# Plain fp32 gates in the first four pairs, rows copied by ScalarE, and a limit on how far GpSimd fetches ahead

## The chip, the cores and the metric

The kernel runs on one core of a Trainium2 chip. Its engines are TensorE (PE, with PEld for the loads of stationary operands), VectorE (DVE), ScalarE (ACT), GpSimd (POOL) and SyncE (SP). The metric is the device time of one execution in microseconds, lower being better.

## The reference

A conditional channel mix, then a mixture of experts with a shared expert, added to x. Cut to what matters:

```python
y = einsum('bct,bcd->bdt', x, weights[conditions])          # 32 samples of 32x256, weights 32x32 each
probs = softmax(xt @ w_router); top_w, top_i = top_k(probs, 4)   # xt: 1024 tokens x 256, 16 experts
top_w = top_w / sum(top_w)
g = silu(xt @ we1[e]) * (xt @ we3[e]) * cw[:, e]            # expert e, hidden size 128
moe_out = sum over e of g @ we2[e]
shared = silu(xt @ ws1) * (xt @ ws3) @ ws2                  # hidden size 512
x + shared / 5 + moe_out * 4 / 5
```

There are T = 1024 tokens of D = 256 values (x is 32 x 32 x 256), each sent to TOP_K = 4 of E = 16 experts. All is fp32.

## The kernel before

**Routing.** After the channel mix the tokens stand in SBUF as y, and their rows go to HBM as y_of. TensorE makes the logits, VectorE picks four experts per token and computes each choice's place in a list of 4096 choices sorted by expert. `choices` (32 small products of 0/1 matrices) inverts that list: token_i says which token stands at each place. The sorted list is 32 tiles of 128 rows. GpSimd fetches tile j from y_of with an indirect DMA into xs[:, j, :].

**Items and pairs.** An item is a tile and one expert that has rows in it: 47 items (32 + 16 - 1), handled two at a time in 24 pairs. Which tile and expert an item has is computed on the chip (`item_rows`), so tiles and experts are addressed by registers. SyncE loads two tile numbers and copies the rows of both items by DMA into xt (a ring of three pairs): `copy_pair`, lines 366 to 376.

**The pair loop** (lines 900 to 952 on TensorE) is a pipeline of three stages. In round i TensorE turns the rows of pair i (four transposes, L903), turns the gated values of pair i - 2 (two, L913), makes gate and up products of pair i - 1 (L927) and down products of pair i - 2 (L945). ScalarE copies turned rows from PSUM (L526) and turned gated values (L522), and applies silu (L530). VectorE makes the gated product (L745) and merges down products into the result tile, masked by row (L759). The order in each engine's queue is that of the code.

**Precision.** A product of fp32 precision is made of three products in a reduced form (fp32r): high by high, high by low and low by high. Every operand is therefore split: ScalarE writes the high part (`high`, L453), VectorE the low part (`low`, L577; L740 for rows; L735 for gated values). The weights come as 20 units (four shared quarters, 16 experts), each with gate, up and down weights, 768 columns. There are nine places for raw units, so SyncE waits for `low(n - 9)` before it loads unit n. Pair 0's gate and up products wait for 15 split units (`dve_lo`).

**Shared expert.** It has eight steps (four quarters by two halves of the tokens). Steps 0 to 3 run ahead of the pair loop, steps 4 to 7 at its end.

**Results.** When enough merges are made, GpSimd scatters each result tile to its places in HBM (L426). SyncE then reads back four results per token (L391), VectorE adds them with the weights top_w (`combine`, L326), and for three token tiles TensorE does it (L968). The output follows.

## Time and profile before

| | before |
|---|---|
| timed runs, median of 3 | 180.61 us |
| lowest, highest | 178.33, 182.55 us |
| the profiled execution's own time | 176.21 us |
| its span | 174.4 us |
| PE busy | 135.7 us |
| DVE busy | 121.9 us |
| ACT busy | 76.4 us |
| POOL busy | 67.7 us |
| mean granted clock of TensorE | 0.948 |

The span is the profiled part from first to last instruction. Busy times overlap, so they don't add up to it. The granted clock is a share of TensorE's full clock; a value near 0.5 is its lower level. A stage's limit is read from what TensorE waits for in it.

### The profile page before, as it was taken

The page shows a single profiled execution, that of the slowest core. Times are in us where ns is not written, and L with a number is a line of the kernel's source. Part 1 is how long each engine was busy: PE and PEld are TensorE (multiplying, and loading weights), DVE is VectorE, ACT ScalarE, POOL GpSimd, SP SyncE. Part 2 cuts the span into 40 slices and gives each one's busy share as a digit, 9 for nine tenths or more (in the row PEclk, how much of TensorE's full clock was granted, in tenths as well). Part 3 has the DMA queues.
Part 4 walks back from the last instruction along what each step waited for, and adds up shares of the span by engine and source line. Part 5 has one row for each costly group of instructions (what it writes and reads, how often), then busy time and mean ns, then how long its engine had stood idle before and what let it go on. Part 6 is the DMA issues. An engine that isn't in the chain of part 4 may idle for free.

```text
span 174.4 us, 3102 instructions
## 1 busy us (share of the span) xinstructions
PE 135.7 (78%) x903; PEld 118.1 (68%) x903; DVE 121.9 (70%) x286; ACT 76.4 (44%) x168; POOL 67.7 (39%) x79
## 2 busy tenths in 40 slices
PE   5956979389852068829979999699999989697940
PEld 2416658178742058729969999699999968586930
DVE  3204689697889838853868886888787762677992
ACT  3004857945276055624674667455454311422000
POOL 1500000000677877777700064666676663100000
PEclk9999999978999557996999999999999999999998
DMA  3545889700299976698651244354543121289633
GB/s 84 198 115 130 243 254 332 218 0 0 76 261 327 317 234 160 170 287 241 200 173 62 67 177 181 107 199 180 190 186 142 70 114 60 54 284 396 265 111 130
DMA packets 29952, 30.50 MB, mean 175 GB/s; under 512 B 4688, under 2 KB 26832, under 8 KB 29936
## 3 DMA queue, kind: packets, MB, share of 16 engines
q1 hardware_dynamic: 22976, 19.41, 34.3%
q0 software_dynamic: 3120, 8.52, 14.8%
q10 hardware_dynamic: 3840, 2.38, 4.5%
q8 instruction: 8, 0.13, 0.3%
q14 instruction: 8, 0.07, 0.1%
HBM read 17.58 MB, written 6.42 MB: 138 GB/s over the span
## 4 chain that ended last, share of the span: by engine, by line
PE 49%; DVE 19%; DMA 9%; SPq 6%; ACT 6%; issue 6%; ACTq 2%; DVEq 1%
PE up_ps L927 17%; PE down_ps L945 9%; PE gate_ps L903 5%; PE gate_ps L854 5%; DVE acc L326 4%; DMA w_raw<-store_t 4%; PE up_ps L854 3%; DVE w_lo L577 3%; PE down_ps L869 3%; SPq L355 3%; PE down_ps L913 2%; DMA g<-in_L_cond_weights,cond_idx 2%; ACT g_hi L494 2%; DVE store_t L759 2%; DVE acc L722 2%
## 5 line engine op out<-in xcount | busy, mean ns | idle before, releaser
L419 POOL DMA_INDIRECT store_t<-y_of,token_i x32 | 33.7, 1052 | 47.0 <-DVE token_i L692 37.5
L426 POOL DMA_INDIRECT result<-store_t,back_i x32 | 31.1, 971 | 30.4 <-DVE store_t L759 25.9
L759 DVE SCALAR_TENSOR_TENSOR store_t<-down_ps,valid,store_t 128x256 f32 x47 | 22.7, 484 | 9.1 <-DVE store_t L759 5.2
L903 PE MATMUL gate_ps<-ident,w_raw 128*128 128x128 f32 x94 | 15.8, 294 | 11.6 <-DMA w_raw<-store_t 11.6
L522 ACT ACTIVATE g_hi<-down_ps 128x256 fp32r<-128x256 f32 (+1 forms) x24 | 9.1, 378 | 25.4 <-PE down_ps L913 25.4
L903 PEld LDWEIGHTS gate_ps<-ident,w_raw 128*128 128x128 f32 x94 | 11.8, 152 | 12.3 <-issue 8.5
L945 PE MATMUL down_ps<-w_hi,g_hi 128*128 x47 | 13.9, 297 | 5.0 <-DVE g_lo L735 4.9
L869 PE MATMUL down_ps<-w_hi,g_hi 128*128 128x256 f32 x32 | 9.5, 298 | 8.5 <-DVE g_lo L600 8.5
L577 DVE TENSOR_TENSOR w_lo<-w_raw,w_hi 128x768 fp32r<-128x768 f32 x10 | 9.4, 952 | 9.6 <-ACT w_hi L453 9.5
L530 ACT ACTIVATE sil<-up_ps 128x256 f32<-128x256 f32 (+1 forms) x24 | 9.1, 379 | 14.8 <-PE up_ps L927 14.8
L927 PE MATMUL up_ps<-w_hi,g_hi 128*128 x48 | 15.2, 317 | 0.0
L927 PE MATMUL up_ps<-w_hi,x_hi 128*128 x46 | 14.3, 312 | 0.0
L927 PE MATMUL up_ps<-w_lo,g_hi 128*128 x48 | 14.1, 293 | 0.0
L927 PE MATMUL up_ps<-w_hi,g_lo 128*128 x48 | 14.1, 293 | 0.0
L745 DVE TENSOR_TENSOR g<-sil,up_ps 128x256 f32<-128x256 f32 (+1 forms) x24 | 9.9, 413 | 5.8 <-ACT sil L530 5.8
L735 DVE TENSOR_TENSOR g_lo<-down_ps,g_hi 128x256 fp32r<-128x256 f32 (+1 forms) x24 | 9.8, 409 | 5.3 <-ACT g_hi L522 5.3
L513 ACT ACTIVATE store_t<-part 128x256 f32<-128x256 f32 x32 | 11.5, 407 | 4.2 <-DVE w_lo L577 4.2
L945 PE MATMUL down_ps<-w_lo,g_hi 128*128 x47 | 13.3, 282 | 0.0
L945 PE MATMUL down_ps<-w_hi,g_lo 128*128 x47 | 13.2, 281 | 0.0
L927 PE MATMUL up_ps<-w_hi,x_lo 128*128 x46 | 13.2, 287 | 0.0
L945 PEld LDWEIGHTS down_ps<-w_hi,g_hi 128*128 128x128 f32 x47 | 8.9, 189 | 6.4 <-issue 6.2
L927 PE MATMUL up_ps<-w_lo,x_hi 128*128 x46 | 13.2, 287 | 0.0
(160 smaller groups left out, 367.9 us busy)
## 6 DMA issues: line engine op xcount, KB each, us to landing
w_raw<-store_t SPq DMA_DIRECT2D x48, 128.0 KB
w_lo<-result SPq DMA_DIRECT2D x8, 512.0 KB, 7.5
store_t<-in_L_ffn_we SPq DMA_DIRECT2D x30, 128.0 KB, 3.4
w_raw<-in_L_ffn_we SPq DMA_DIRECT2D x18, 128.0 KB, 3.4
w_raw<-in_L_ffn_ws SPq DMA_DIRECT2D x12, 128.0 KB, 2.6
acc<-in_x SPq DMA_DIRECT2D x2, 512.0 KB, 4.5
y_of<-store_t ACTq DMA_DIRECT2D x1, 1024.0 KB, 7.4
out<-acc ACTq DMA_DIRECT2D x8, 128.0 KB, 1.8
```

The lines of the kernel that those rows point to most:

```text
L419: pool.indirect_dma_start(xs[:, j, :], None, y_of, bass.IndirectOffsetOnAxis(ap=token_i[:, j:j + 1], axis=0),).then_inc(tile_in[j % TT], 16)
L426: pool.indirect_dma_start(result, bass.IndirectOffsetOnAxis(ap=back_i[:, j:j + 1], axis=0), merged[:, j, :], None,).then_inc(result_out[j ...
L513: act.activation(merged[:, j, :], part[:, 0:1].to_broadcast((P, D)), ACT.Copy, scale=0.0).then_inc(t_zero, 1)
L577: dve.tensor_tensor(low_of(n), raw(n), high_of(n).bitcast(F32), ALU.subtract).then_inc(dve_lo, 1)
L735: dve.tensor_tensor(tg[1][:, b, 0:m, :], gt_ps[b][:, 0:m, :], tg[0][:, b, 0:m, :].bitcast(F32), ALU.subtract).then_inc(t_g_lo, 1)
L745: dve.tensor_tensor(t_gated[:, b, 0:m, :], t_sil[:, b, 0:m, :], gu_ps[b][:, 0:m, H:2 * H], ALU.mult).then_inc(t_g, 1)
L759: dve.scalar_tensor_tensor(out=into, in0=out_ps[n % 2][:, h, :], scalar=valid[:, it:it + 1], in1=into, op0=ALU.mult, op1=ALU.add).then_inc ...
L854: last = pe.matmul(ps[h][:, :], w13(a, m, kd), b[:, kd, h * HALF:(h + 1) * HALF], start=(n == 0), stop=(n == 3 * KD - 1))
L869: last = pe.matmul(down_ps[h][j][:, i * D:(i + 1) * D], a[:, h, c:c + P], w2(b), start=(s % STEPS < 2 and m == 0 and i == 0), stop=(s % ST ...
L903: last = pe.transpose(xt_ps[b][:, h, k * P:(k + 1) * P], xt[:, r, h, k * P:(k + 1) * P], ident[:, :])
L927: last = pe.matmul(gu_ps[b][:, h, :], tx[a][b][:, h, k * P:(k + 1) * P], of(w, experts[h], k * 2 * H, (k + 1) * 2 * H), start=(m == 0), st ...
L945: last = pe.matmul(out_ps[b][:, h, :], tg[a][:, b, h, :], of(w, experts[2 + h], 2 * KD * H, WC), start=(m == 0), stop=(m == 2))
```

## The change

- The first four pairs (`PLAIN = 4`) take gate and up weights as they came from HBM and rows as turned, in plain fp32: one product in place of three. From pair 4 on, the split form stays.
- All down products, of pairs and of the shared expert, are plain fp32. Down weights are not split; they come in four large loads (w_2) behind the others. A unit is 512 columns, and there are 13 raw places and three in xt for units 0, 1 and 15, so no load of experts 0 to 13 waits for VectorE.
- ScalarE copies the pairs' rows from xs to xt, reading at a register's address. SyncE no longer does.
- GpSimd fetches tile j (j from 10 on) only when (j - 8) // 2 pairs have been turned.
- Result tiles are cleared two at a time, the first eight by ScalarE ahead of the loop, the others by VectorE in rounds 4 to 15.
- Ahead of the loop: the logits come out as 32 small products with tokens on partitions, without a turn; the row comparisons are 32 small operations in place of four large ones; the token list stands ahead of the item rows on VectorE, and weights are computed in round 10.
- At the end: of the eight token tiles, ScalarE scales four and VectorE adds them in pairs, VectorE combines two and TensorE two; SyncE issues the output.
- Loads of gate and up weights and of router weights read two neighbouring rows per partition (1 KB), and tokens are numbered accordingly.

The core of the diff (empty lines left out):

```diff
-    RAW_PLACE = [2, 3, 4, 5, 6, 7, 0, 1, 8]
...
+    LEAD = 8
...
+    HI_ROWS = [15, 2, 3]
+    HI_G = [[4, 5], [6, 7], [8, 9], []]
+    LO_FRONT = [15, 2, 3, 4, 5, 6, 7, 8]
...
-    PE_TILES = [5, 6, 7]
-    BACK_ORDER = [0, 1, 5, 2, 6, 3, 7, 4]
...
+    PE_TILES = [6, 7]
     LATE_ITEM = {UNITS - LATE + i: T // P * (TOP_K - LATE + i) for i in range(LATE)}
-    assert C * C == T and NSH == RAW and NSH == 2 * FRONT and E % RAW == 0 and H == P and D == 2 * H and HALF == 512 and TH == 4 and TK == TILES
...
+                    sp.wait_ge(dve_lo, turn[n - (UNITS - 2) + FRONT] + 1)
+                for m in range(2):
+                    dst = raw_at[n].rearrange("p (m k h) -> p m k h", m=2, k=KD)[:, m, :, :]
+                    sp.dma_start(dst, sources[m]).then_inc(w_in[n], 16)
...
+            sp.dma_start(w_2[:, E:E + FRONT, :], ws2[0:FRONT * H].rearrange("(s h) d -> h s d", h=H)).then_inc(w_2_in, 16)
+            load(UNITS - LATE)
+            for n in range(2, UNITS - LATE):
...
-            def copy_pair(n):
-                registers = [sp.alloc_register(f"tile{n}_{i}") for i in range(2)]
-                sp.load(registers, item_t_i[0:1, 2 * n:2 * n + 2])
-                tiles = [sp.snap(r, donate=True, min_val=0, max_val=TILES - 1) for r in registers]
...
-                    sp.wait_ge(dve_lo, UNITS - 1)
-                    for u in range(UNITS, UNITS + NSH - FRONT):
-                        load(u)
+            for q in range(4):
+                e = slice(q * E // 4, (q + 1) * E // 4)
+                sp.dma_start(w_2[:, e, :], we2[e].rearrange("e h d -> h e d")).then_inc(w_2_in, 16)
+            for n in range(UNITS - 2, E + NSH):
+                load(n)
+            sp.wait_ge(dve_lo, turn[FRONT + 4] + 1)
+            sp.dma_start(raw[:, 4, :].rearrange("p (s d) -> p s d", d=D), ws2[FRONT * H:NSH * H].rearrange("(s h) d -> h s d", h=H)).then_inc(w_2_late, 16)
...
+                if j == E // 2:
+                    pool.wait_ge(items_out, 1)
+                if j >= LEAD + 2:
+                    pool.wait_ge(t_turned, (j - LEAD) // 2)
                 pool.indirect_dma_start(
...
-            def shared_high(s):
-                h = s % 2
-                act.wait_ge(g_done, s + 1)
-                if s >= 2:
-                    act.wait_ge(down_done, s - 1)
-                act.activation(g_hi[:, h, :], g[:, h, :], ACT.Copy).then_inc(g_hi_done, 1)
...
-                shared_high(s)
...
-            def zero(j):
-                act.activation(merged[:, j, :], part[:, 0:1].to_broadcast((P, D)), ACT.Copy, scale=0.0).then_inc(t_zero, 1)
-            act.wait_ge(zeroed, 2)
-            act.wait_ge(dve_lo, UNITS - LATE)
-            zero(0)
...
+                    act.wait_ge(t_turned, n - RING + 1)
...
+                for i in range(halves(n)):
+                    j = 2 * n + i
+                    if j < TILES:
+                        act.wait_ge(tile_in[j % TT], 16 * (j // TT + 1))
+                    act.activation(xt[:, n % RING, i, :], xs[:, bass.ds(tiles[j], 1), :].rearrange("p a d -> p (a d)"), ACT.Copy).then_inc(xt_out, 1)
+            copy_pair(0)
+            for n in HI_BEHIND[-1]:
+                high(n)
...
-                    act.activation(tg[0][:, b, 0:m, :], gt_ps[b][:, 0:m, :], ACT.Copy).then_inc(t_g_hi, 1)
+                    act.activation(gt[:, b, 0:m, :], gt_ps[b][:, 0:m, :], ACT.Copy).then_inc(t_g_out, 1)
...
+                    act.activation((x_hi[:, b, :, :] if n >= PLAIN else x_f[b])[:, 0:m, :], xt_ps[b][:, 0:m, :], ACT.Copy).then_inc(t_x_hi, 1)
...
-                for j in range(2 * i + 1, min(2 * i + 3, TILES)):
-                    if j == 12:
-                        act.wait_ge(dve_lo, UNITS)
-                    zero(j)
-                if i in SPLIT:
...
+                if i + 1 < PAIRS:
+                    copy_pair(i + 1)
+                for n in HI_BEHIND.get(i, []):
+                    high(n)
...
+            def weigh(t):
+                act.wait_ge(back[t], 16)
+                for k in range(TOP_K):
+                    act.activation(back_in[t][:, k, :], back_in[t][:, k, :], ACT.Copy, scale=top_w[:, t, k:k + 1]).then_inc(weighted, 1)
...
+                    dve.wait_ge(down_done, 3 if s == 3 else s - 1)
...
-            item_bounds()
-            gated_low(0)
+            gated(0)
             rows_hot(1)
             rows_hot(2)
+            gated(1)
             rows_hot(3)
-            gated(1)
+            gated(2)
+            item_bounds()
+            dve.wait_ge(inverted, 1)
+            chain(dve.tensor_copy(token_f[:, :], dest_ps[:, 1, :]))
+            dve.scalar_tensor_tensor(out=token_i[:, :], in0=dest_ps[:, 0, :], scalar=float(TT), in1=token_f[:, :],
+                                     op0=ALU.mult, op1=ALU.add).then_inc(token_done, 1)
...
+            low(LO_FRONT[1])
+            low(LO_FRONT[2])
+            gated(3)
+            for n in LO_FRONT[3:]:
                 low(n)
...
-            def down(s):
+            def down(s, halves=range(2)):
                 h, u = s % 2, shared_unit(s // 2)
-                pe.wait_ge(g_hi_done, s + 1)
-                pe.wait_ge(g_lo_done, s + 1)
-                if s == 1:
-                    pe.wait_ge(back_done, 1)
...
+                pe.wait_ge(g_done, s + 1)
...
+                for j in halves:
...
-                        for m, (a, b) in enumerate([(g_hi, high_of(u)), (g_hi, low_of(u)), (g_lo, high_of(u))]):
-                            last = pe.matmul(down_ps[h][j][:, i * D:(i + 1) * D], a[:, h, c:c + P], w2(b),
-                                             start=(s % STEPS < 2 and m == 0 and i == 0), stop=(s % STEPS >= 2 and m == 2), skip_group_check=True)
-                last.then_inc(down_done, 1)
+                        last = pe.matmul(down_ps[h][j][:, i * D:(i + 1) * D], g[:, h, c:c + P], w2_shared(s // 2),
+                                         start=(s in (0, 1, STEPS, STEPS + 1) and i == 0), stop=(s in (STEPS - 2, STEPS - 1, LAST_STEP - 2, LAST_STEP - 1)),
...
-                if s == 1:
-                    down(0)
+            pe.wait_ge(w_2_in, 16)
+            down(0)
+            pe.wait_ge(dve_lo, 2)
+            gate_up(2, 0)
+            gate_up(2, 1)
+            down(1, [0])
             choices()
             gate_up(3, 0)
             gate_up(3, 1)
-            down(1)
+            item_rows()
             down(2)
-            pe.wait_ge(g_done, STEPS - 1)
-            item_rows()
-            down(STEPS - 1)
+            pe.wait_ge(back_done, 1)
+            pe.wait_ge(items_done, 4)
+            down(1, [1])
+            down(3)
...
-                    pe.wait_ge(xt_in[r], (n // RING) * 32 + 32)
+                    pe.wait_ge(xt_out, min(2 * n + 2, ITEMS))
...
-                    pe.wait_ge(t_x_lo, n + 1)
                     if n == 0:
-                        pe.wait_ge(dve_lo, UNITS - LATE)
+                        for u in range(FRONT, UNITS - LATE):
+                            pe.wait_ge(w_in[u], 32)
+                    if n < PLAIN:
+                        pe.wait_ge(t_x_hi, n + 1)
+                    else:
+                        pe.wait_ge(t_x_lo, n - PLAIN + 1)
+                    if n == PLAIN:
+                        pe.wait_ge(dve_lo, turn[UNITS - LATE - 1] + 1)
...
+                        if n < PLAIN:
+                            for k in range(KD):
+                                last = pe.matmul(gu_ps[b][:, h, :], x_f[b][:, h, k * P:(k + 1) * P], pair_of(raw, experts[h], k),
+                                                 start=(k == 0), stop=(k == KD - 1))
+                            continue
...
-                    pe.wait_ge(t_g_lo, n + 1)
+                        gate_up(STEPS, 0)
+                    pe.wait_ge(t_g_out, n + 1)
...
-                        for m, (a, w) in enumerate([(0, w_hi), (1, w_hi), (0, w_lo)]):
-                            last = pe.matmul(out_ps[b][:, h, :], tg[a][:, b, h, :], of(w, experts[2 + h], 2 * KD * H, WC),
-                                             start=(m == 0), stop=(m == 2))
+                        last = pe.matmul(out_ps[b][:, h, :], gt[:, b, h, :], w2_of(experts[2 + h]), start=True, stop=True)
...
-                    if n == PAIRS - 2:
-                        pe.wait_ge(dve_lo, UNITS + 1)
-                        gate_up(STEPS, 0)
-                        gate_up(STEPS, 1)
+            gate_up(STEPS, 1)
+            gate_up(STEPS + 1, 0)
```

What stands in ScalarE's queue for one round of the loop. Before; g_hi and x_hi at L526 are the high parts of the turned rows, store_t at L513 are the cleared result tiles:

```order
L522 ACTIVATE g_hi<-down_ps01 128x256
L526 ACTIVATE x_hi<-gate_ps1 128x512
L530 ACTIVATE sil<-up_ps0 128x256
L513 ACTIVATE store_t<-part 128x256 x2
L522 ACTIVATE g_hi<-down_ps00 128x256
```

After, one round from pair 4 on; store_t here are the fetched rows, xt what TensorE turns next:

```order
L524 ACTIVATE gt<-down_ps01 128x256
L528 ACTIVATE x_hi<-gate_ps1 128x512
L532 ACTIVATE sil<-up_ps0 128x256
L511 ISA
L511 ACTIVATE xt<-store_t 128x256
L511 ISA
L511 ACTIVATE xt<-store_t 128x256
```

Two clearings of 256 columns have made room for two copies of 256 columns, at the same place behind silu; each copy takes its address from a register.

TensorE's queue at the end of one round and the start of the next. Before, six down products, then the transposes:

```order
L945 MATMUL down_ps<-w_hi,g_hi 128x256
L945 MATMUL down_ps<-w_hi,g_lo 128x256
L945 REGISTER_ALU
L945 MATMUL down_ps<-w_lo,g_hi 128x256
L903 MATMUL gate_ps<-ident,w_raw 128x128 x4
L892 TENSOR_LOAD item_e_i
L913 MATMUL down_ps<-ident,g 128x128 x2
L927 ISA
L927 MATMUL up_ps<-w_hi,g_hi 128x256
```

After, in the first rounds (w_raw before and xt now hold the pair's rows, raw the unsplit weights):

```order
L986 MATMUL down_ps<-w,gt 128x256
L986 ISA
L986 MATMUL down_ps<-w,gt 128x256
L935 MATMUL gate_ps<-ident,xt 128x128 x4
L923 TENSOR_LOAD item_e_i
L945 MATMUL down_ps<-ident,g 128x128 x2
L964 ISA
L964 MATMUL up_ps<-raw,sil 128x256
```

The order of the four kinds of work in a round is the same; the down products are two in place of six.

VectorE's queue ahead of the loop, around the token list (L692 before, L689 now). Before:

```order
L672 TENSOR_TENSOR store_t<-count_r,row_f 128x1024 x3
L593 TENSOR_TENSOR g<-sil,up_ps 128x512
L653 TENSOR_SCALAR ended<-end_i,part 128x16
...
L692 CAST token_i<-token_f 128x32
L693 SCALAR_TENSOR_TENSOR back_i<-token_f,down_ps 128x32
L600 TENSOR_TENSOR g_lo<-g,g_hi 128x512
```

After:

```order
L677 TENSOR_SCALAR store_t<-store_t 128x128 x8
L604 TENSOR_TENSOR g<-sil,up_ps 128x512
L677 TENSOR_SCALAR store_t<-store_t 128x128 x16
L604 TENSOR_TENSOR g<-sil,up_ps 128x512
L677 TENSOR_SCALAR store_t<-store_t 128x128 x8
L604 TENSOR_TENSOR g<-sil,up_ps 128x512
...
L689 SCALAR_TENSOR_TENSOR token_i<-down_ps,store_t 128x32
```

The gated products of steps 0, 1 and 2 now stand between the comparisons, and the item rows have moved behind the token list.

## Rows read from the trace of the kernel before

**Rows 1.** The page, part 1: busy time, share and instructions of each engine.

```profile
PE 135.7 (78%) x903; PEld 118.1 (68%) x903; DVE 121.9 (70%) x286; ACT 76.4 (44%) x168; POOL 67.7 (39%) x79
```

**Rows 2.** Stage windows: us, busy of PE, PEld, DVE, ACT, POOL, granted clock, DMA share, GB/s.

```profile
43.70:63.60 19.90, 8.58 (x53) 7.04 (x51) 15.32 (x24) 8.00 (x12) 15.44 (x13) 0.84 0.80 246
63.60:79.50 15.90, 11.44 (x70) 10.31 (x71) 11.15 (x20) 8.00 (x20) 11.94 (x14) 0.82 0.72 210
79.50:143.00 63.50, 59.74 (x491) 58.25 (x490) 48.90 (x105) 33.83 (x87) 34.47 (x36) 0.99 0.43 151
...
147.90:174.40 26.50, 17.72 (x100) 15.07 (x98) 19.43 (x45) 4.21 (x7) 0.97 (x1) 0.98 0.57 204
```

**Rows 3.** Chain that ended last, in order of time: start us, us, what.

```profile
57.24 0.68 SPq L368
...
64.68 2.84 PE up_ps L927 x12
...
74.75 3.56 DMA w_raw<-store_t
```

**Rows 4.** The same chain, one round of the pair loop.

```profile
94.98 0.71 PE down_ps L945 x6
95.69 0.44 PE gate_ps L903 x4
96.12 0.22 PE down_ps L913 x2
96.34 1.47 PE up_ps L927 x12
```

**Rows 5.** Timeline, ahead of the pairs: start us, us, engine, line, tiles.

```profile
30.10 0.17 DVE L639 CAST row_f<-row_i 128x32 f32<-128x32 int32 x1
...
41.49 1.54 PE L837 MATMUL down_ps<-store_t 128*128 128x96 bf16 x32
...
43.51 0.18 DVE L692 CAST token_i<-token_f 128x32 int32<-128x32 f32 x1
```

**Rows 6.** Timeline of VectorE, 148 to 175 us: twelve products of 128x128.

```profile
151.79 2.44 DVE L769 TENSOR_SCALAR store_t<-ident,top_w 128x128 f32<-128x128 f32 x12
```

**Rows 7.** Timeline of GpSimd: fetches 1, 4 and the idle time before them.

```profile
44.50 1.65 POOL L419 DMA_INDIRECT store_t<-y_of,token_i  x1 [37.55 <-DVE token_i L692]
...
49.23 1.43 POOL L419 DMA_INDIRECT store_t<-y_of,token_i  x1 [0.30 <-issue]
```

**Rows 8.** Timeline of ScalarE in a steady round.

```profile
113.62 0.38 ACT L530 ACTIVATE sil<-up_ps 128x256 f32<-128x256 f32 x1 [0.56 <-PE up_ps L927]
113.91 0.71 ACT L513 ACTIVATE store_t<-part 128x256 f32<-128x256 f32 x2
...
115.28 0.59 ACT L526 ACTIVATE x_hi<-gate_ps 128x512 fp32r<-128x512 f32 x1
```

**Rows 9.** DMA issues by line: count, median us to landing.

```profile
store_t<-y_of,token_i POOLq DMA_INDIRECT x32, 4.0
```

**Rows 10.** The chain once more: plain products of 256 columns, two records each.

```profile
20.18 0.86 PE down_ps L810 x4
```

**Rows 11.** Timeline of VectorE: two merges of one pair.

```profile
114.45 0.48 DVE L759 SCALAR_TENSOR_TENSOR store_t<-down_ps,valid,store_t 128x256 f32 x1
115.15 0.48 DVE L759 SCALAR_TENSOR_TENSOR store_t<-down_ps,valid,store_t 128x256 f32 x1 [0.21 <-DVE store_t L759]
```

**Rows 12.** A second answer by windows: one round, columns as in rows 2.

```profile
94.98:97.78 2.80, 2.80 (x26) 2.78 (x26) 2.35 (x6) 1.86 (x5) 0.00 (x0) 1.00 0.29 99
```

**Rows 13.** Line 391, the reads back: durations in ns, first and last start, landing.

```profile
L391 SPq DMA_DIRECT2D w_lo<-result x8: 320/434/1416, 151.1 to 155.9; - x8
...
DMA to landing us min/median/max: 4.3/7.5/9.7
```

**Rows 14.** Timeline of VectorE after the last merge, its last two groups.

```profile
160.80 5.96 DVE L326 SCALAR_TENSOR_TENSOR acc<-w_lo,top_w,acc 128x256 f32<-128x256 f32 x12
...
170.05 1.29 DVE L722 SCALAR_TENSOR_TENSOR acc<-down_ps,acc 128x512 f32<-128x512 f32 x2
```

More of the change, by code:

```diff
@@ L245, in adaln_ffn @@
         tile_in = [sem(f"tile_in{r}") for r in range(TT)]
-        xt_in = [sem(f"xt_in{r}") for r in range(RING)]
+        xt_out = sem("xt_out")
+        t_cleared = sem("t_cleared")
         t_turned = sem("t_turned")
@@ L746, in _ @@
                 if i < 2:
-                    add_shared(i, STEPS - 1 + i)
-                if i in SPLIT:
-                    low(SPLIT[i])
+                    add_shared(i, STEPS // 2 * (i + 1))
+                for n in SPLIT.get(i, []):
+                    low(n)
+                if i == 10:
+                    weights()
+                if ZEROED <= i < TILES // 2:
+                    dve.wait_ge(xt_out, 2 * i + 2)
+                    dve.memset(merged[:, 2 * i:2 * i + 2, :], 0.0).then_inc(t_cleared, 1)
+                if i % 6 == 1 and (first := 2 * (i - 1)) < ITEMS_UP:
+                    registers = [dve.alloc_register(f"merge{first + n}") for n in range(12)]
+                    dve.wait_ge(items_done, 4)
+                    dve.load(registers, item_t_i[0:1, first:first + 12])
+                    tiles += [dve.snap(r, donate=True, min_val=0, max_val=TILES - 1) for r in registers]
                 if (n := pair_at(i, 2)) is not None:
@@ L811, in token_rows @@
                 last.then_inc(row_done, 1)
[L813 to L819 removed]
+            for j in range(4):
                 token_rows(j)
```

454 lines of the change are left out of this document (220 added, 234 removed).

## The prediction

> **What bounds the kernel now.** The page comes first: TensorE is busy 135.7 of 174.4 us [rows 1]. No engine is near the whole span, so the question is which stage lets TensorE wait. The stage windows answer it [rows 2]. From 43.7 to 63.6 us it is busy 8.58 of 19.9 us, from 63.6 to 79.5 us 11.44 of 15.9 us and at a granted clock of 0.82, from 79.5 to 143 us 59.74 of 63.5 us, and after the last merge (147.9 us) 17.72 of 26.5 us. The first two and the last are where a change can find time. Between them the kernel is TensorE's own pace plus a few holes.
>
> What fills the first two windows is read in the chain of waits in order of time [rows 3]: SyncE loads tile numbers into registers (0.68 us at 57.24) and then issues the copies of a pair's rows; the first gate and up products start only at 64.68, and at 74.75 such a copy is waited for again, for 3.56 us, because the loads of the last shared weights stand ahead of it in SyncE's queue. These loads are late in turn because a buffer of raw weights comes free only when VectorE has made its low part.
>
> In the steady part the pieces of one round follow each other from 94.98 to 97.81, 2.83 us [rows 4]: six down products 0.71, four transposes 0.44, two transposes 0.22, twelve gate and up products 1.47 (I take 1.43, which the sum of 2.80 for a round leaves them). So a round is TensorE's sum. The third window's 3.8 us without a product [rows 2] are holes in a few rounds.
>
> **The change, part by part.** Every step is placed on the clock of the profiled execution.
>
> *Ahead of the pairs.* I give nothing for the logits' new form (32 small products in place of eight wide ones and eight transposes), and leave the start of the ranks where it is. In the profile the 32 small products that make the token list start at 41.49 and take 1.54 [rows 5], behind down products that wait for a high and a low part. After, those wait for the gated product alone. VectorE has it after one group of eight row comparisons: the nearest row is a 128x128 product with a scalar, 2.44 us for twelve, 0.203 each [rows 6], so from 30.3, where the row numbers are made [rows 5], 30.3 + 1.6 + 0.7 = 32.6. Four plain products cost 1.72 (below), step 2's 12 products of 512 columns cost 2.8 (the columns of 24 of those in rows 4), half of step 1's down products 0.86, the 32 small products 1.5: in all 39.5, and the token list stood at 43.69 in the profile [rows 5]. VectorE has step 2's product and seven small operations first, so I take 40.6, 3.1 us earlier. GpSimd's first fetch moves from 44.50 to about 41.3 [rows 7]. Then in VectorE's queue stand the rest of the token list's work and thirteen small operations for the items (together 2.7), one low part, five small operations on item numbers (0.9), two low parts and the last gated product (0.7 each): 40.6 + 2.7 + 0.7 + 0.9 + 1.4 + 0.7 = 47.0. TensorE's last down products (1.72) end at 48.8 and the first transposes follow.
>
> The first gate and up products then need: transposes 0.44, ScalarE's copy of the turned rows 0.59 [rows 8], rows of pair 1 copied, and four transposes. Pair 1 needs tile 3, issued 4.7 us after the first fetch in the profile's rhythm [rows 7] and landing 4.0 us after issue [rows 9]: 50.0. Two copies and the transposes give 51.3. In the profile it was 64.68. **First term: minus 13.4 us.** It rests on two removals: four pairs use raw weights, so the wait for fifteen split units goes, and SyncE's copies go. What is late next is weights from HBM: 16 units of 256 KB, 2.1 MB of the down weights and 0.26 MB shared, 6.5 MB between 14.5 and 48.8 us, is 191 GB/s, beside 1 MB of rows written and the first fetches; the window at 43.7 shows 246 GB/s [rows 2], so it is covered, not by much. If it is not, each MB costs 4 us.
>
> *Plain products.* Each plain product has two records in the trace: four records took 0.86 us [rows 10], so 0.43 us for one of 256 columns. Three reduced ones took 0.71 / 2 = 0.355 [rows 4]. So the plain form is dearer by 0.075 per product of TensorE's time; what it saves is a split of the gated values per pair on ScalarE and VectorE (128x256, some 0.4 each) that no round waits for now. The Trainium skill speaks against it too: "FP8 and Floating Point Precision", TensorE Precision Notes, has true fp32 as four passes through the array, so four against three, and by four times the 0.119 us of one reduced product it would be 0.475; the round would be 0.09 longer than by the row. The row is taken. Per pair the down products go from 0.71 to 0.86, and in the first four pairs the gate and up products from 1.43 to 1.72.
>
> *Rows copied by ScalarE.* This is the term that decides the loop. In ScalarE's queue a pair's copies stand behind the silu of the pair two before, and that silu waits for the gate and up products; TensorE's next transposes wait for both copies. In the profile the same place holds two clearings of the same size, whose end nobody waited for: silu starts at 113.62, the two clearings are over at 114.62 [rows 8]. So copies end 1.03 us after the gate and up products, and transposes can start at 1.11 (0.08 for the signal). TensorE's down products end at 0.86, so it waits 0.25. A round is 1.43 + 1.11 + 0.44 + 0.22 = 3.20, in the first four 3.49. A copy that reads at a register's address is not shown on ScalarE. Bounds: 0.30 from start to start, as the clearings; 0.69, as VectorE's merges, which do address by register and also wait for each other (114.45 to 115.15) [rows 11]. I take the first, since the copies are not chained. Three times in the loop ScalarE also loads twelve registers there, by SyncE's 0.68 us [rows 3], of which I take 0.55 as not overlapped: 1.65.
>
> VectorE is busy 2.35 us in a round of 2.80 [rows 12]. The change takes away the low part of the gated values (about 0.4) and adds a clearing of 512 elements (about 0.5): 2.5 in 3.2. In four late rounds a split weight adds 0.7, which makes 3.2; what it delays is needed a whole round later. Covered; without that cover it would be up to 0.7 in each of four rounds.
>
> *GpSimd.* The lead limit holds tile 10 until pair 0 is turned, and tile 31 until pair 10 is. The rhythm of the profile, 1.58 us per tile over the first three [rows 7], reaches these tiles later or within a microsecond, and their pairs come five rounds (16 us) after. Cost nothing. The scatters start after 16 merges and keep up with them, as in the profile.
>
> *Loop.* From the first gate and up products: 4 x 3.49 + 19 x 3.20 + 1.65 = 76.4; then the last half pair, the down products, the gate product of step 4 that stands ahead of the last down product, and the merge: 0.72 + 0.86 + 0.11 + 1.4 + 0.43 + 0.6 = 4.1. Sum 80.5, so the last merge ends at 131.8. In the profile it was 147.9 - 64.68 = 83.2. **Second term: minus 2.7.** The holes go (of the 83.2 us, 24 rounds of 2.80 explain 67 and the end of the loop 4, so about 12 are holes), and the longer rounds give most of it back.
>
> *Tail.* In the profile the reads back are issued 3.2 us after the last merge, over 4.8 us, and land 4.3 us after issue at the least [rows 13], and VectorE adds twelve pieces in 5.96 and ends at 171.34, 3.06 before the end [rows 14]. After: reads from 135.0; first data 4.3 later; ScalarE scales sixteen pieces at 0.30; VectorE's first joined addition (1.22 + 0.7 + 0.7, by 1.29 for two of 512 elements [rows 14]) ends at 144.5, the last gated product 145.2, then 2.0, 0.7, 2.6, 0.7, 2.0, 0.7 and 0.7: 154.6. TensorE needs 5 x 1.4 + 2 x 1.4 + 16 x 0.43 + 3.4 from 131.2, about 151.3, so VectorE ends last. With 3.1 for the output: 157.7. **Third term: 25.9 against 26.5, minus 0.6.**
>
> **Sum.** 174.4 - 13.4 - 2.7 - 0.6 = 157.7 us of span. The profiled execution took 176.21 for a span of 174.4, so 159.5. The three timed runs have a median of 180.61, from 178.33 to 182.55, all above the profiled one, by 2.5% at the median. I name 161 for the median of the changed kernel, between 159.5 and 163.5.
>
> **Rivals.** *A, the copies are hidden.* If silu and copies end within the down products' 0.86, rounds are 2.95 and 3.24: 23 x 0.25 less, 5.8 us, 155. The clearings' 1.00 us from the silu's start speaks against it. Chance 0.15.
> *B, the copies cost what register-addressed merges cost.* Then they end at 0.3 + 0.2 + 0.69 + 0.41 = 1.6, a round is 3.74: 0.54 x 23 = 12.4 more, 173, still 2 to 4% faster. For it: the only register-addressed rows I have. Against: their 0.21 idle is a wait on each other. Chance 0.15.
> *C, slower: the fetches bind.* The pairs start 13 us earlier and GpSimd only 3. Pair n waits for tile 2n + 1. At 1.58 us per tile a pair's two tiles take 3.2 us, a round. If VectorE's denser work, or the wait for turned pairs, takes GpSimd to 2.0, sixteen rounds are 4.0, 13 us more, near 174; from 2.4 us per tile on, the kernel is slower by over 2%. For it: the first fetch alone took 1.65 [rows 7]. Against: the second and third together took 3.1, and the lead gives each tile sixteen microseconds. Chance 0.09, a third of it on each side.
> *D, TensorE's clock drops.* In the profile it was 0.82 where TensorE sat idle for microseconds, 0.99 from 79.5 on with 6% idle [rows 2]. Waits of 0.25 in 3.2 are 8%. Not taken as a case of its own.
>
> **Numbers.** Forecast 0.61, A 0.15, B 0.15, C 0.09. The forecast's own range is 155 to 166. Range for 8 in 10: from 150 (A with weights and logits earlier by 4) to 173 (B). About 2% is what a measurement of this kernel can tell from no change. Faster by over 2%: 0.91; within: 0.05 (C's middle and the end of B); slower: 0.04 (C).
>
> **What would show it.** First gate and up products near 51 us. TensorE's transposes waiting for ScalarE's row copies, about 0.25 us in every round, and rounds of 3.2. Plain products of 256 columns at 0.43. SyncE's queue free of copies. Last merge near 132, and VectorE the last engine before the output. It is wrong if the transposes wait for DMA (C), if rounds are 2.95 (A) or 3.7 (B), or if the weights of unit 14 land after 50 us.

## The result, and the profile after

The changed kernel takes 169.87 us at the median of ten runs (167.65 to 174.4), the kernel before 180.62 (176.32 to 183.04): a ratio of 0.952, 95% interval 0.939 to 0.965. Executions of either kernel fall into a faster and a slower state; ratios here compare fast runs with fast runs, medians are over all runs. The changed kernel is faster, by 4.8% in the ratio with an interval of 3.5 to 6.1%, where the forecast of 161 stood for 10.9%. Its profiled execution took 168.0 us for a span of 166.0; the prediction had added up 159.5 and 157.7.

The page of the changed kernel, part 1 and TensorE's clock over 40 slices, against [rows 1]:

```profile
PE 142.2 (86%) x816; PEld 114.8 (69%) x816; DVE 103.7 (62%) x273; ACT 82.3 (50%) x201; POOL 65.1 (39%) x79
...
PEclk9998799999999999999999999999999999999995
```

TensorE is busy 86% of the span, against 78%. That alone doesn't tell where the time went; the stages do.

Three stages by windows (us, busy of PE, PEld, DVE, ACT, POOL, granted clock, DMA share, GB/s), cut where [rows 2] was: from the token list to the first gate and up products, from there to the last merge, and the tail.

```profile
42.79:54.91 12.12, 8.59 (x40) 6.23 (x39) 10.92 (x32) 4.72 (x11) 8.91 (x9) 1.00 0.29 87
54.91:140.03 85.12, 77.52 (x503) 65.28 (x504) 55.73 (x118) 48.02 (x129) 51.44 (x55) 1.00 0.29 98
...
140.03:166.00 25.97, 19.53 (x88) 16.05 (x86) 14.06 (x22) 8.28 (x19) 1.90 (x2) 0.92 0.58 218
```

| from, to | before | predicted | after |
|---|---|---|---|
| start to first gate and up products | 64.68 | 51.3 | 54.91 |
| these to the last merge | 83.2 | 80.5 | 85.1 |
| last merge to the end | 26.5 | 25.9 | 26.0 |
| span | 174.4 | 157.7 | 166.0 |

The start gained 9.8 us, not 13.4, and the loop, from which 2.7 were to be gained, lost 1.9. The tail is as forecast. Of the 8.3 us by which the span is longer than forecast, 3.6 lie in the start and 4.6 in the loop. The waits of the changed kernel (us in total, times, longest) name the place in the loop:

```profile
PEld gate_ps L935 <- ACT xt L511: 17.9, 23, 1.6
...
PE gate_ps L935 <- ACT xt L511: 8.9, 22, 1.4
...
POOL store_t L405 <- PE gate_ps L935: 8.1, 6, 1.9
```

TensorE's transposes wait for ScalarE's copies in 22 rounds, as the prediction said. What it missed is how long the round around this wait is. The chain that ended last, over one round (its last piece is cut by the window's end):

```profile
101.10 0.66 PE gate_ps L935 x4
101.76 0.22 PE down_ps L945 x2
101.98 1.45 PE up_ps L970 x12
...
103.44 0.02 ACT sil L532
...
103.72 0.05 ACT xt L511
...
104.03 0.41 ACT xt L511
...
104.49 0.33 PE gate_ps L935
```

No engine works through the whole round: it is a loop of latencies that passes from TensorE to ScalarE and back, from transposes (101.10) to transposes (104.49), 3.39 us. The four transposes take 0.66, the two behind them 0.22, twelve products 1.45, and from their end to the next transposes SiLU and two copies take 1.07. In [rows 4] the four transposes took 0.44.

ScalarE's timeline shows the same from its side, and at 113.62 one of three rounds in which twelve registers are loaded:

```profile
103.44 0.38 ACT L532 ACTIVATE sil<-up_ps 128x256 f32<-128x256 f32 x1 [0.56 <-PE up_ps L970]
103.72 0.71 ACT L511 ACTIVATE xt<-store_t 128x256 f32 x2
...
106.84 0.38 ACT L532 ACTIVATE sil<-up_ps 128x256 f32<-128x256 f32 x1 [0.56 <-PE up_ps L970]
...
113.62 0.38 ACT L532 ACTIVATE sil<-up_ps 128x256 f32<-128x256 f32 x1 [0.56 <-PE up_ps L970]
114.55 0.72 ACT L511 ACTIVATE xt<-store_t 128x256 f32 x2 [0.55 <-issue]
```

Between SiLU's start and the copies' start lie 0.28 us in the first of these rounds and 0.93 in the one with the load. The copies themselves keep the clearings' pace of [rows 8], 0.71 for two, so the register's address made them no longer.

In the chain of the front, the channel mix runs on TensorE (15.16 to 20.6), then the logits:

```profile
15.16 2.08 PE gate_ps L823 x8
17.23 1.51 PE up_ps L823 x8
...
20.63 3.48 PE down_ps L834 x32
...
54.91 2.00 PE up_ps L964 x8
...
70.01 1.46 PE up_ps L970 x12
```

### The profile page after: what moved, and what is told of

Its sections match the earlier page's. It is cut to its first block, busy times and chain, and to the rows that moved or that the text cites. A ratio compares the mean times of both kernels' runs of the same rounds, so it can differ in the third digit from the quotient of the medians.

```text
span 166.0 us, 2810 instructions
## 1 busy us (share of the span) xinstructions
PE 142.2 (86%) x816; PEld 114.8 (69%) x816; DVE 103.7 (62%) x273; ACT 82.3 (50%) x201; POOL 65.1 (39%) x79
## 4 chain that ended last, share of the span: by engine, by line
PE 46%; DVE 16%; ACT 12%; DMA 10%; issue 7%; ACTq 4%; POOL 2%; DVEq 0%; POOLq 0%; SPq 0%
PE up_ps L970 17%; PE gate_ps L935 9%; ACT xt L511 8%; PE up_ps L964 4%; PE down_ps L945 3%; PE down_ps L893 3%; POOL result L412 2%; DMA g<-in_L_cond_weights,cond_idx 2%; DMA raw<-result 2%; PE down_ps L834 2%; DVE acc L789 2%; DVE w_lo L588 2%; PE gate_ps L823 2%; ACT raw L546 2%; DMA store_t<-cond_of 2%
## 5 line engine op out<-in xcount | busy, mean ns | idle before, releaser
L986 PE MATMUL down_ps<-w,gt 128*128 x94 | 24.3, 380 | 0.0
L935 PE MATMUL gate_ps<-ident,xt 128*128 128x128 f32 x94 | 15.5, 287 | 8.9 <-ACT xt L511 8.9
L935 PEld LDWEIGHTS gate_ps<-ident,xt 128*128 128x128 f32 x94 | 10.0, 141 | 18.0 <-ACT xt L511 17.9
L511 ACT ACTIVATE xt<-store_t 128x256 f32 x47 | 16.8, 407 | 5.1 <-DVE valid L703 3.3
L737 DVE TENSOR_TENSOR x_lo<-gate_ps,x_hi 128x512 fp32r<-128x512 f32 (+1 forms) x20 | 13.5, 675 | 8.2 <-ACT x_hi L528 7.8
L986 PEld LDWEIGHTS down_ps<-w,gt 128*128 128x128 f32 x94 | 16.4, 190 | 1.5
L970 PEld LDWEIGHTS up_ps<-w_hi,x_lo 128*128 128x128 f32 x78 | 14.9, 191 | 0.0
L970 PEld LDWEIGHTS up_ps<-w_hi,x_hi 128*128 128x128 f32 x78 | 14.8, 190 | 0.0
L970 PEld LDWEIGHTS up_ps<-w_lo,x_hi 128*128 128x128 f32 x78 | 14.8, 190 | 0.0
L588 DVE TENSOR_TENSOR w_lo<-raw,w_hi 128x512 fp32r<-128x512 f32 x17 | 11.1, 687 | 2.8 <-ACT w_hi L437 2.8
L528 ACT ACTIVATE x_hi<-gate_ps 128x512 fp32r<-128x512 f32 (+1 forms) x20 | 11.6, 582 | 0.0
```

The source lines that it names most:

```text
L511: act.activation(xt[:, n % RING, i, :], xs[:, bass.ds(tiles[j], 1), :].rearrange("p a d -> p (a d)"), ACT.Copy).then_inc(xt_out, 1)
L528: act.activation((x_hi[:, b, :, :] if n >= PLAIN else x_f[b])[:, 0:m, :], xt_ps[b][:, 0:m, :], ACT.Copy).then_inc(t_x_hi, 1)
L588: dve.tensor_tensor(low_of(n), raw_at[n], high_of(n).bitcast(F32), ALU.subtract).then_inc(dve_lo, 1)
L737: dve.tensor_tensor(x_lo[:, b, 0:m, :], xt_ps[b][:, 0:m, :], x_hi[:, b, 0:m, :].bitcast(F32), ALU.subtract).then_inc(t_x_lo, 1)
L935: last = pe.transpose(xt_ps[b][:, h, k * P:(k + 1) * P], xt[:, r, h, k * P:(k + 1) * P], ident[:, :])
L970: last = pe.matmul(gu_ps[b][:, h, :], (x_hi, x_lo)[a][:, b, h, k * P:(k + 1) * P], pair_of(w, experts[h], k), start=(m == 0), stop=(m == 3 ...
```

## The experiments

Eleven kernels beside the change. All times in the first column are medians. The stretch from the first pair's SiLU to the last one's start (24 SiLUs, read from that line's row in each trace) is a clean measure of the loop: it doesn't hold the front's spread. "Token list" is the start of the operation on VectorE that makes it. "Clock" is the mean granted clock from 12 to 40 us, most of the time ahead of the list. "A steady round" is the commonest distance of two SiLUs in the split rounds. "Noise" are products ahead of the first real work on TensorE whose results nobody uses; the kernels have eight.

| kernel | us | clock | token list | first SiLU | to last SiLU | a steady round |
|---|---|---|---|---|---|---|
| before | 180.62 | 0.94 | 43.5 | 67.5 | 73.5 | 2.80 |
| changed | 169.87 | 0.94 | 42.6 | 56.9 | 79.6 | 3.39 |
| copies ahead of SiLU | 155.32 | 0.94 | 42.0 | 56.4 | 68.5 | 2.95 |
| one copy more per pair | 174.89 | 0.94 | 42.7 | 57.1 | 86.2 | 3.69 |
| the same, copies ahead of SiLU | 159.87 | 0.88 | 44.4 | 58.7 | 70.8 | 3.04 |
| register loads a round earlier | 165.27 | 0.82 | 45.2 | 59.6 | 77.7 | 3.39 |
| copies by DMA | 159.3 | 0.76 | 46.6 | 61.3 | 68.4 | 2.95 |
| no plain pair | 174.13 | 0.82 | 45.5 | 63.4 | 78.8 | 3.39 |
| no lead limit | 169.42 | 1.00 | 40.9 | 55.2 | 79.5 | 3.39 |
| 12 products of noise | 165.89 | 1.00 | 40.6 | 55.0 | 79.5 | 3.39 |
| 4 products of noise | 170.24 | 0.90 | 42.0 | 56.3 | 79.5 | 3.39 |
| combined | 154.99 | 1.00 | 40.9 | 55.2 | 68.4 | 2.95 |
| combined, no plain pair | 160.26 | 0.88 | 44.5 | 62.3 | 67.5 | 2.95 |

The kernel before, run beside these, had medians of 179.1 to 180.5; ratios are to those runs. The stretch and the round of one profile hardly differ from another's where the loop is the same (79.5 to 79.6 in four kernels), while the list's time does. It goes with the clock: at 1.00 the list comes at 40.6 to 40.9, at 0.94 (leaving out the kernel before) at 42.0 to 42.7, at 0.88 at 44.4 and 44.5, at 0.82 at 45.2 and 45.5, at 0.76 at 46.6; only the kernel with 4 products (0.90, 42.0) is out of line. No run sets the clock by itself, so this is a relation and not a shown cause; but what an edit of the loop does is read from the stretch, and not from medians alone. The two ends (no lead limit, then copies by DMA; the granted clock is the seventh number):

```profile
12.00:40.00 28.00, 23.88 (x166) 20.82 (x166) 19.51 (x86) 18.46 (x39) 0.00 (x0) 1.00 0.85 252
```

```profile
12.00:40.00 28.00, 23.83 (x117) 20.91 (x118) 14.73 (x62) 12.71 (x26) 0.00 (x0) 0.76 0.78 239
```

**Where the copies stand.**

```diff
+                if i + 1 < PAIRS:
+                    copy_pair(i + 1)
                 if (n := pair_at(i, 1)) is not None:
                     act.wait_ge(t_gate_up, n + 1)
                     act.activation(t_sil[...], gu_ps[b][...], ACT.Silu).then_inc(t_silu, 1)
...
-                if i + 1 < PAIRS:
-                    copy_pair(i + 1)
```

> The changed kernel with one edit: ScalarE makes the two copies of the next pair ahead of the SiLU of this pair, not behind it. Theory L (a round is a loop of latencies: SiLU, two copies, transpose, twelve products to their last result, SiLU again; 3.40 us by the changed kernel's trace, and no engine is full): with the copies ahead of the SiLU they run while TensorE still multiplies, TensorE's transposes wait for no copy, and a round falls from 3.39 to about 2.95 to 3.0 us, the pace of TensorE's own work; over some 20 rounds that is 8 to 9 us, 170 to 161-162 us, and the waits of TensorE for the copies (22 waits, 8.9 us) are gone. Rival T (TensorE or VectorE is full, and the wait only stands where the slack shows): rounds stay at 3.3 to 3.4 us and the time within 1% of 170. Rival S (the copies now stand ahead of the SiLU and hold it up, since they wait for the next pair's rows): rounds of 3.5 us or more, 172 us or more.

155.32 us, 0.869 of the kernel before (0.862 to 0.876). Theory L holds, and the gain was larger than it said: most rounds are 2.95 as expected, and the stretch fell by 11.1 us, as all 23 rounds gain and not some 20, and the rounds with register loads, 2.77 to 2.93, are no longer than the others. (The medians differ by 14.6; what goes beyond the stretch is not explained by this edit.) ScalarE's timeline, one round, and TensorE's chain, one round (90.10 to 93.05), of this kernel:

```profile
91.66 0.39 ACT L524 ACTIVATE gt<-down_ps 128x256 f32<-128x256 f32 x1 [0.62 <-PE down_ps L945]
91.94 0.59 ACT L528 ACTIVATE x_hi<-gate_ps 128x512 fp32r<-128x512 f32 x1
92.42 0.72 ACT L511 ACTIVATE xt<-store_t 128x256 f32 x2
93.08 0.38 ACT L534 ACTIVATE sil<-up_ps 128x256 f32<-128x256 f32 x1
```

```profile
90.10 0.87 PE down_ps L986 x4
90.97 0.44 PE gate_ps L935 x4
91.40 0.22 PE down_ps L945 x2
91.62 1.43 PE up_ps L970 x12
93.05 0.87 PE down_ps L986 x4
```

The copies (92.42) lie under the twelve products, and the four transposes take 0.44 again. The same four in the timeline of this kernel, and after the wait of the changed one:

```profile
90.80 0.60 PE L935 MATMUL gate_ps<-ident,xt 128*128 128x128 f32 x4
```

```profile
101.10 0.66 PE L935 MATMUL gate_ps<-ident,xt 128*128 128x128 f32 x4 [0.22 <-ACT xt L511]
```

In the stream they start 0.17 before the down products end (90.97), after the wait nothing covers their start: that is most of the 0.22. The chain now holds TensorE alone: 0.87 for the plain down products (two of them, in four records), 0.44, 0.22, 1.43, with no wait. Over the whole loop it is busy nearly always:

```profile
54.43:128.30 73.87, 73.31 (x503) 66.64 (x504) 54.79 (x118) 46.91 (x128) 51.41 (x54) 1.00 0.32 113
```

**One copy more.**

```diff
+                    if i == 0 and n >= RING:
+                        act.activation(y_hi[...], xs[:, bass.ds(tiles[j], 1), :]..., ACT.Copy)
```

> The changed kernel plus one more register-addressed copy of a 128x256 row block in each of the pairs 3 to 23 (21 copies into a buffer that nobody reads any more; work that the result doesn't need), ahead of the two that TensorE waits for. Theory L (the two copies lie on the loop of latencies that sets a round): each of those rounds is longer by the pace of one copy, 0.28 to 0.36 us, so the stretch from the first to the last transpose grows from 80.8 us by 6 to 7.5 us. Rival (something else sets the round and the copies only look late): under 2 us.

The extra copy writes over the y_hi buffer, which, against what the expectation says, the shared expert still reads after the loop; so the output differs, and the other instructions are the same. (With a buffer of its own for such a copy the kernel finds no room in SBUF, so that form has no time.) The stretch grew by 6.6 us, as theory L said, 0.32 for each of 21 copies. ScalarE's timeline has it at 100.21:

```profile
99.93 0.38 ACT L534 ACTIVATE sil<-up_ps 128x256 f32<-128x256 f32 x1 [0.56 <-PE up_ps L972]
100.21 0.41 ACT L512 ACTIVATE y_hi<-store_t 128x256 fp32r x1
100.51 0.71 ACT L513 ACTIVATE xt<-store_t 128x256 f32 x2
```

> The same extra copy, with the copies ahead of the SiLU (the order that took the stretch from the first to the last transpose to 69.8 us). Theory L: here the copies lie under TensorE's twelve products, TensorE is the bound, and the extra 21 copies cost under 1 us. Rival (ScalarE's total work sets rounds in either order): plus 6 to 7.5 us as in the other.

The same extra copy, the same buffer, in the other order: plus 2.3 us on 68.5, not under 1 and not 6 to 7.5. So most of it is hidden. A steady round is 3.04 in place of 2.95; which wait takes the 0.09 is open.

**The loads of registers.** `load_tiles(i + 2)` stands behind the copies of the round before.

> The changed kernel with ScalarE's loads of twelve registers moved: each stands behind the two copies of the round before, where ScalarE waits for TensorE anyway, and no longer ahead of the copies. Theory L with the load on the loop: the three rounds that are longer by 0.72 us (SiLU-to-copy) are as long as their neighbours, minus 2 us (168 us). Rival: the three longer rounds have another cause (a late row, VectorE), and nothing moves.

The third of the rounds that were long, in this kernel:

```profile
114.97 0.38 ACT L540 ACTIVATE sil<-up_ps 128x256 f32<-128x256 f32 x1 [0.56 <-PE up_ps L980]
115.25 0.71 ACT L519 ACTIVATE xt<-store_t 128x256 f32 x2
```

From SiLU to copies it is 0.28 here, too. The long rounds of 4.11, 4.11 and 4.05 us became 3.39, 3.52 and 3.48, and the stretch fell by 1.9, as theory L said. That is the edit's effect on the loop; the median fell by 4.6, and the rest is not told apart from the spread of the front.

**Copies by DMA, the rest of the change kept.** SyncE issues them as in the kernel before, with the loads of units 16 to 19 between them.

> The changed kernel with its pairs' rows copied by DMA from SyncE's queue as in the kernel before (ring of three, loads placed between the copies), all else as changed: plain gates in front, row fetches at most ten tiles ahead. It splits the change in two. If the plain gates and the earlier first products carry the gain and ScalarE's copies give some back to the loop: rounds of 2.9 to 3.1 us, and 163 to 167 us. If the copies by DMA were what held rounds in the kernel before (chain of waits there through SyncE's copies, landing 3.6 us): rounds of 3.4 us or more and 170 us or more.

159.3 us, 0.877 (0.866 to 0.889). Rounds are 2.95, and the waits of TensorE for copies are down to two:

```profile
PE gate_ps L952 <- DMA xt<-store_t: 1.3, 2, 1.0
```

So moving the copies to ScalarE, at the place where the change put them, cost the loop 11.2 us. Ahead of the SiLU they cost it nothing: the stretch is 68.5 there and 68.4 here. The rest of the change is worth far more than the whole of it. In the chain of the kernel before, a split on VectorE (69.57) released six loads on SyncE, and behind them stood the copy of [rows 3] that was waited for.

**No plain pair.** `PLAIN = 0`, and all early weights are split ahead of the loop, in the changed and in the combined kernel.

> The changed kernel with no plain pair: every gate's weights are split into high and low parts, as in the kernel before, the splits of the first four ahead of the loop. If the split of the early weights is what the start waits for: first gate products 4 to 9 us later (59 to 64 us against 54.9) less about 0.3 us in each of four rounds: plus 3 to 8 us, 173 to 178 us. If the splits fit beside the list and the fetch: no later start, minus 1.2 us, 168.5 us.

> The combined kernel (copies ahead of the SiLU, register loads a round earlier, 12 products of noise) with no plain pair: all of the early weights split ahead of the loop. With the waits for the copies gone the four plain rounds cost TensorE their full difference (sixteen plain products of 0.43 against twelve of 0.12 each per pair in the trace, some 0.4 us a round), so dropping them should save 1.2 to 2 us in the loop; and the first gate products wait for the split as they did without plain pairs before (3.4 us on VectorE's part): net plus 1.5 to 3 us, 156.5 to 158 us. If the plain form is not what let the loop start early, the net is minus 1 to 2.

174.13 and 160.26 us, against 169.87 and 154.99. Part of either difference is the token list, 3 to 4 us later with the front's spread (clock 0.82 and 0.88). From the list to the first SiLU, where that spread is left out, it takes 17.9 and 17.8 us without plain pairs, 14.35 in both with them. So in both kernels the plain pairs pay, by about 3.5 us ahead of the loop less 0.8 in it. The waits of TensorE in the first:

```profile
PE gate_ps L935 <- ACT xt L511: 8.9, 22, 1.4
PE gate_ps L823 <- DMA store_t<-cond_of: 3.6, 1, 3.6
PE up_ps L970 <- DVE x_lo L737: 3.4, 1, 3.4
```

The last row is the split's price at the start, 3.4 us. What plain products cost in return is small: 0.8 us of the stretch to the last SiLU in both kernels (68.35 against 67.51 in the combined one, where 1.2 to 2 were expected). The stretch holds three of the four plain rounds, 0.3 us each. The expectation's sixteen products of 0.43 are four: eight records, 1.74 us in the chain against 1.45 for the twelve.

**The lead limit.** `LEAD = 32`.

> The changed kernel with GpSimd's fetches of rows not held to ten tiles ahead of the pair that TensorE turns (lead limit 32, never reached). My theory: the limit held GpSimd six times (8.1 us) but nobody waited for the rows, so within 1% of 170 us, fetches end some 3 us earlier. Rival: unlimited fetches crowd the weights' loads on the DMA engines, and the time goes up by 1 to 3 us.

169.42 us, not told apart from 169.87, and the stretch is 79.5 against 79.6. GpSimd's fetches (duration in ns, first and last start) of this kernel, and of the changed one:

```profile
L405 POOL DMA_INDIRECT store_t<-y_of,token_i x32: 942/946/1440, 41.8 to 81.9; - x32
```

```profile
L405 POOL DMA_INDIRECT store_t<-y_of,token_i x32: 940/946/1437, 43.6 to 89.5; - x32
```

From first to last fetch it takes 40.1 us without the limit and 45.9 with it, 5.8 less where 3 were expected, and no engine waits for it.

**Noise ahead of the first work.** `WARM = 12`, then `WARM = 4`.

> The changed kernel with 12 in place of 8 products of noise on TensorE before the first real work. In the changed kernel's trace TensorE was at a granted clock of 0.50 from 15 to 18 us after an idle stretch, with products of 0.94 to 2.08 us where the kernel before has 0.89 to 1.16 at 1.00. If the idle stretch is the cause: granted clock near 1.0 there, ranks ready 1.0 to 1.6 us earlier (26.8 to 27.3 against 28.35), and as much off the end, 168.5 us. If the clock there has another cause or the ranks wait for something else: no change of the ranks' time beyond 0.5 us.

> The changed kernel with 4 in place of 8 products of noise, so that TensorE idles longer before its first real work. If that idle stretch is what lets the granted clock fall to 0.50 in the front: lower clock there (0.50 to 0.80 in most of 15 to 30 us), token list at 45 to 47 us against 40.7 where the clock stays at 1.00, and 171 to 175 us. If the clock falls for another reason: the same spread as with 8, median 170, list between 40.7 and 45.

Three windows of the changed kernel, then of that with 12 (the granted clock is the seventh number; 0.50 is the lower level, 1.2 GHz):

```profile
12.00:15.00 3.00, 0.17 (x1) 0.00 (x0) 0.00 (x0) 0.50 (x1) 0.00 (x0) 1.00 0.59 128
15.00:18.00 3.00, 2.84 (x13) 2.85 (x14) 0.79 (x2) 0.72 (x2) 0.00 (x0) 0.50 0.35 101
18.00:21.00 3.00, 3.00 (x27) 3.00 (x26) 1.93 (x3) 1.53 (x3) 0.00 (x0) 0.93 0.85 249
```

```profile
12.00:15.00 3.00, 2.99 (x10) 1.21 (x9) 0.26 (x1) 0.63 (x1) 0.00 (x0) 1.00 0.53 121
15.00:18.00 3.00, 3.00 (x28) 3.00 (x27) 1.68 (x3) 1.44 (x3) 0.00 (x0) 1.00 0.52 146
18.00:21.00 3.00, 3.00 (x30) 3.00 (x28) 2.46 (x7) 1.47 (x3) 0.00 (x0) 1.00 0.94 284
```

With 12 TensorE is busy from 12 to 15 us in place of 0.17 us, the clock stays at 1.00 (2.4 GHz), and the four runs lie at 165.7 to 167.9 us, against 167.65 to 174.4. The ranks (L851, the first products behind the choice of experts) start at 26.4 against 28.35. With 4 the clock was 0.50 from 12 to 15 us and 0.54 from 15 to 18, but the rest of the expectation failed: the token list came at 42.0 and the median is that of 8.

The profiled run without lead limit had a clock of 1.00 throughout the front after the same idle stretch (TensorE busy 0.13 us from 12 to 15), and its channel mix is 1.4 us shorter than in the changed kernel (4.04 from 14.87 to 18.91, against 5.47 from 15.16 to 20.63):

```profile
14.87 1.21 PE gate_ps L823 x8
16.08 0.94 PE up_ps L823 x8
...
18.91 3.48 PE down_ps L834 x32
```

So the idle stretch doesn't force the drop. Over all profiles of the changed kernel and its variants the clock from 15 to 18 us was below 1.00 in six of the eight with 8 products (0.50 to 0.69) and at 1.00 in all three with 12; in one of these three (combined, no plain pair) it dipped later all the same, to seven and five tenths in the sixth and seventh of the 40 slices. Filling the stretch goes with the drop's absence right behind it; these few profiles don't show that it prevents it.

**Combined:** copies ahead, loads earlier, 12 products.

> Copies ahead of the SiLU, register loads behind the copies of the round before, and 12 in place of 8 products of noise ahead of the first real work on TensorE (so that it isn't idle before the embedding conditions come). Theory L and the clock as cause of the slow logits: minus 8 to 9 for the order, minus 1 to 2 for the loads (less than alone, since the load no longer stands on a loop that waits), minus 1.5 for the front: 158 to 160 us. If rounds are set by TensorE or VectorE: 166 to 170 us.

154.99 us (154.28 to 156.04), 0.868 (0.861 to 0.874): it beats both kernels. It is 3 us under the expected range, and it is not told apart from the 155.32 of the copies' place alone (stretch 68.4 against 68.5). With copies off the chain, the register loads no longer matter.

## Why the prediction was right and wrong

**Direction and where it comes from: right. The loop's sign: wrong.** The start is where the gain is, the transposes wait for ScalarE's copies in nearly every round (0.22 us in the round shown, 0.25 forecast), and the tail takes 26.0 (25.9 forecast). The holes of the loop went, as forecast: from SiLU to SiLU the kernel before has rounds of 3.69, 7.94, 4.58 and 4.53 between those of 2.80, the changed one has none over 3.73 but the three with register loads. But the loop was to be 2.7 us shorter and is 1.9 longer, because the round was put too short.

**The round, "1.43 + 1.11 + 0.44 + 0.22 = 3.20": mis-sized at the transposes.** Measured: 1.45 + 1.07 + 0.66 + 0.22 = 3.39 (rounded pieces). The 0.44 for four transposes was taken from [rows 4], where TensorE never stops and one instruction covers the end of another. After a wait they take 0.66, and 0.44 again where the copies stand ahead of the SiLU and nothing is waited for. The round is 0.19 longer than forecast (0.24 in the plain ones), in 23 rounds about 4.6 us. That is as much as the loop's whole miss, 85.1 - 80.5; the register loads' 0.5 comes on top, and the rounds near the end (3.01) and the end itself give about as much back. The Trainium skill has this as a rule ("TensorE: Matmul & The Clock Gate", Single matmul latency and Back-to-back issue gap): a lone product shows its whole latency, a stream of them only the step from one to the next. By its two formulas, which are for bf16 products, the difference for 128 columns would be, as an estimate, some 0.16 us; the trace, with 0.22 for a restart of fp32 transposes, agrees in kind and lies 0.06 above.

**The register loads, 0.55 each: mis-sized.** Rounds with a load are longer by 0.66 to 0.72, 0.5 us more over three. The run that moves them confirms that they are on the path.

**Plain products at 0.43: right for down products.** Two, in four records, take 0.87 on the chain of the kernel with copies ahead. By four passes, the rule of the Trainium skill that the prediction weighed ("FP8 and Floating Point Precision", TensorE Precision Notes), its estimate was 0.95; the trace stays with the row. (That estimate took 0.119, the pace of a whole reduced product, for one pass, so 0.87 speaks against this working and not by itself against four passes.) In plain rounds eight records of gate and up products take 1.74, where 1.72 was forecast. The first three rounds are longer by 0.29 to 0.34 than a steady one, where 0.29 was forecast.

**The start, 51.3: 3.6 us too early.** Four parts. *"I give nothing for the logits' new form, and leave the start of the ranks where it is"*: the ranks start at 28.35, not 25.7. Of these 2.6 us, 0.7 is that the channel mix starts at 15.16, where it started at 14.49 in the profile before (line below), and 1.4 went with the clock of 0.50 from 15 to 18 us: in the two profiles of the changed loop whose front stays at 1.00 (no lead limit, 12 products) the channel mix takes 4.04 and not 5.47, and the ranks start at 26.6 and 26.4. The other 0.5 lies in the work that was given nothing. At a clock of 1.00 the channel mix takes 4.04 where it took 3.84, and from its end to the ranks it is 7.7 where it was 7.4: the chain now goes through the token rows (L841) and ScalarE's copies of them, and the mask, ready at 27.57, waits 0.8 us for those copies. From ranks to list it took 14.2, 0.7 less than forecast. From the list to the first transposes it took 8.9, not 8.2, and from these to the first products 3.4, not 2.5: the second pair's transposes wait 1.4 for the copies, and another 0.8 lies ahead of the first plain product in which the profile shows no release. The weights are not it: the last of the early loads landed at 43.0, so that part of the prediction held. The channel mix of the kernel before:

```profile
14.49 1.16 PE gate_ps L792 x8
```

**Rivals.** A (copies hidden) didn't come about, but is what the kernel becomes with the copies ahead of the SiLU: 2.95, as worked out there. B (copies at the merges' pace) is refuted by 0.71 for two. C (fetches bind) is refuted by the changed kernel's waits, where no copy of rows waits for a DMA, and by the run without the limit. (B's pieces, 1.43 + 1.6 + 0.44 + 0.22, add up to 3.69 and not to 3.74; nothing hangs on it.) D, not taken as a case, was right for the loop, where the clock stays at 1.00, and wrong to look only there: the front has the idle stretch, and a clock of 0.50 from 15 to 18 us.

**What it should have asked.** The prediction found that the copies stand behind the SiLU and priced this place against no other. Rounds had been 2.80 before and became 3.39; 11 us of the loop were to be had by exchanging the order of two pieces of ScalarE's work.

**Still open:** why the clock in the front falls in some executions and not in others, and the 0.8 us ahead of the first plain product.

## To carry to other kernels

When an engine waits in every round, add up the round as latencies along the loop, and take the first products after a wait without the overlap that a stream gives them (0.66 us here in place of 0.44). In an in-order queue, put work whose inputs are ready ahead of the operation that waits for the other engine: here that is worth 11 of 80 us, while copies by DMA and copies by ScalarE at the right place give the same loop (68.4 and 68.5). Split a large change into its parts before it is judged by its sum: this one holds a part that gains 20 us and a part that loses 11.

## What the runs showed that was not expected

- Behind a wait of TensorE four fp32 transposes take 0.66 us instead of 0.44, most of it because the end of the work before no longer covers their start.
- ScalarE reads rows at a register's address at the pace of fixed ones, 0.71 us for two 128x256 copies; a load of twelve registers ahead of them makes a round 0.7 us longer.
- The granted clock in the front differs between executions of nearly the same instructions: 0.50 at 15 to 18 us in the changed kernel, 1.00 in the one without lead limit. The time of the token list goes with the front's mean clock: 40.6 us at 1.00, 46.6 at 0.76.
